# A four-layer graph network on one core: own rows added by VectorE, source counts from paired one-hots, 20 dense blocks

### What does this kernel compute?

```python
x = _layernorm(x + _L0_gnn_ref(x, ...))   # attention over 4 heads, two gathered rows per node
x = _layernorm(x + _L1_gnn_ref(x, W))     # h = x @ W; out[dst] += norm * h[src], norm from in-degrees
x = _layernorm(x + _L2_gnn_ref(...))      # twice: relu(gcn_layer); edge weights, self loops, bias
x = _layernorm(x + _L3_gnn_ref(x, W))     # h = x @ W.T; sums run the other way, out[src] += h[dst]

def gcn_layer(x, row, col, w, W, b, n):
    x = x @ W
    deg = segment_sum(w, col); dinv = rsqrt(deg)
    norm = dinv[row] * w * dinv[col]
    return segment_sum(norm[:, None] * x[row], col) + b
```

### Which lines change?

Three things change, and two constants of padding with them.

1. `ND` is 20: block 29 becomes dense. Pass two and three gather 29 x 18 = 522 chunks each and run 20 x 49 = 980 units each; pass one builds `AW` for one more block. `BORDER` and `complete` move accordingly.
2. The two identity products are gone. A new VectorE step `own`, due two chunks before a block is complete, computes `hb = H * d2 + bias`; the scaling of the sums then adds `hb` in place of the bias.
3. The 128-wide one-hots of the source counts are made two columns at a time (four instructions of 256 elements in place of one of 1024), so that neighbouring elements of a column lie 2 elements apart. The 49-wide ones stay as they were. The constant `irep` (1024 elements) becomes `irep2` (256) and `irep49` (392).

```diff
-ND = 19
+ND = 20
@@ follow_pass
+        if p > 1:
+            V_.append((max(k - 2, 0), ("own", b)))
@@ follow (VectorE)
-                    done(e.scalar_tensor_tensor(out=hbi, in0=sums(p, b), scalar=d2[:, sl], in1=b1[:, :],
-                                                op0=ALU.mult, op1=ALU.add), ("sum", 2, b))
+                elif kind == "own":
+                    w.wait_ge(L["b1" if p == 2 else "b2"], 16)
+                    rows_there(w, p, b)
+                    if i < 3:
+                        w.wait_ge(s_tr, turn_at(p + 1, 0))
+                    elif p == 2:
+                        w.wait_ge(s_tr, turn_at(3, i - 2))
+                    else:
+                        after(("sum", 3, ORDER[3][i - 3]))
+                    done(e.scalar_tensor_tensor(out=hbi, in0=H[:, b, :], scalar=d2[:, sl], in1=(b1 if p == 2 else b2)[:, :],
+                                                op0=ALU.mult, op1=ALU.add), ("own", p, b))
+                elif kind == "bias" or kind == "sum" and p == 2:
+                    after(("own", p, b))
+                    done(e.scalar_tensor_tensor(out=hbi, in0=sums(p, b), scalar=d2[:, sl], in1=hbi,
+                                                op0=ALU.mult, op1=ALU.add), ("bias", b) if p == 3 else ("sum", 2, b))
@@ degrees (VectorE)
-                done(e.tensor_tensor(ol, irep[:, :, 0:g], lof[:, c0:c0 + g].unsqueeze(1).to_broadcast([P, P, g]), ALU.is_equal))
+                for q in range(0, g, 2):
+                    g2 = min(2, g - q)
+                    done(e.tensor_tensor(column_pair(B, q)[:, :, 0:g2], irep2[:, :, 0:g2],
+                                         lof[:, c0 + q:c0 + q + g2].unsqueeze(1).to_broadcast([P, P, g2]), ALU.is_equal))
@@ degrees (TensorE)
-                    ins = e.matmul(PR[:, 0:NBK], ol[:, :, i], oh[:, :, i], start=c0 + i == 0, stop=c0 + i == EC - 1)
+                    ins = e.matmul(PR[:, 0:NBK], column_pair(B, i)[:, :, i % 2], oh[:, :, i], start=c0 + i == 0, stop=c0 + i == EC - 1)
@@ unit (TensorE)
-                if s_ == NBK - 1:
-                    rows_there(p, b)
-                    e.matmul(ps, ident[:, :], H[:, b, :], start=False, stop=False)
@@ aggregate (TensorE)
-                    if c == 0 and p > 1:
-                        rows_there(p, b)
-                        e.matmul(ps[:, 0:D], ident[:, :], H[:, b, :], start=False, stop=False)
@@ gpsimd
-                        io(irep[:, :, :], [[1, P], [0, 8]])
+                        io(irep2[:, :, :], [[1, P], [0, 2]])
+                        io(irep49[:, :, :], [[1, NBK], [0, 8]])
@@ reload (SyncE): H is loaded anew for pass three
+                w.wait_ge(s_v, max(at["own", 2, b] for b in (range(7 * r, min(7 * r + 7, NBK - 1)) if r < 7 else [NBK - 1])))
```

More of the change, by code:

```diff
@@ L46 @@
 NAW, NR = 4, 3
-FILL_B, FILL_C = 2232, 492
+FILL_B, FILL_C = 2232, 444
 class Lane:
@@ L620, in program @@
         hi, lof = sb("hi", [P, EC], BF16), sb("lof", [P, EC], BF16)
-        irep = sb("irep", [P, P, 8], BF16)
+        irep2, irep49 = sb("irep2", [P, P, 2], BF16), sb("irep49", [P, NBK, 8], BF16)
         big = [sb(f"big{i}", [P, 8 * (P + NBK)], BF16) for i in range(2)]
@@ L791, in built, with column_pair, rows_there @@
             w.wait_ge(s_v, at["bad"])
+        def column_pair(B, q):
+            return B[:, q // 2 * 2 * P:(q // 2 + 1) * 2 * P].rearrange("p (j g) -> p j g", g=2)
+        def rows_there(w, p, b):
+            if p == 2:
+                w.wait_ge(s_ev, project_of(2, b) + 1)
+            else:
+                w.wait_ge(s_h3[b // 7 if b < NBK - 1 else 7], 16)
         NORM = {0: 0, 1: 1, 3: 2, 4: 3}
@@ L1080, in follow @@
                     done(e.tensor_scalar(q2[:, b, 1:2], PA[b % 2][:, D:D + 1], 1.0, 1e-30, ALU.add, ALU.max), ("wdeg", b))
-                elif kind == "sum" and p == 2:
-                    w.wait_ge(L["b1"], 16)
-                    w.wait_ge(s_tr, turn_at(3, i - 2) if i >= 3 else turn_at(3, 0))
-                    done(e.scalar_tensor_tensor(out=hbi, in0=sums(p, b), scalar=d2[:, sl], in1=b1[:, :],
-                                                op0=ALU.mult, op1=ALU.add), ("sum", 2, b))
-                elif kind == "bias":
-                    w.wait_ge(L["b2"], 16)
-                    if i >= 3:
-                        after(("sum", 3, ORDER[3][i - 3]))
[L1090 to L1093, removed]
+                elif kind == "own":
[5 more added lines that the diff above has]
+                        w.wait_ge(s_tr, turn_at(3, i - 2))
+                    else:
+                        after(("sum", 3, ORDER[3][i - 3]))
+                    done(e.scalar_tensor_tensor(out=hbi, in0=H[:, b, :], scalar=d2[:, sl], in1=(b1 if p == 2 else b2)[:, :],
[4 more added lines that the diff above has]
+                                                op0=ALU.mult, op1=ALU.add), ("bias", b) if p == 3 else ("sum", 2, b))
                 elif kind == "rest":
@@ L1142, in degrees @@
                 g = min(8, EC - c0)
-                ol = B[:, 0:g * P].rearrange("p (j g) -> p j g", g=g)
                 oh = B[:, 8 * P:8 * P + g * NBK].rearrange("p (j g) -> p j g", g=g)
                 w.wait_ge(s_dgs, i - 1)
-                done(e.tensor_tensor(ol, irep[:, :, 0:g], lof[:, c0:c0 + g].unsqueeze(1).to_broadcast([P, P, g]), ALU.is_equal))
-                done(e.tensor_tensor(oh, irep[:, 0:NBK, 0:g], hi[:, c0:c0 + g].unsqueeze(1).to_broadcast([P, NBK, g]),
+                for q in range(0, g, 2):
+                    g2 = min(2, g - q)
+                    done(e.tensor_tensor(column_pair(B, q)[:, :, 0:g2], irep2[:, :, 0:g2],
+                                         lof[:, c0 + q:c0 + q + g2].unsqueeze(1).to_broadcast([P, P, g2]), ALU.is_equal))
+                done(e.tensor_tensor(oh, irep49[:, :, 0:g], hi[:, c0:c0 + g].unsqueeze(1).to_broadcast([P, NBK, g]),
                                      ALU.is_equal), ("degS", i))
@@ L1255, in behind_ @@
                     if b == 0:
-                        w.wait_ge(s_io, 8)
+                        w.wait_ge(s_io, 9)
                         after("keysS")
@@ L1751, in unit @@
                         w.wait_ge(s_kw, ND * NSG)
-                if s_ == NBK - 1:
-                    rows_there(p, b)
-                    e.matmul(ps, ident[:, :], H[:, b, :], start=False, stop=False)
-                rows_there(p, s_)
+                rows_there(w, p, s_)
                 w.wait_ge(s_la[n_ % NAW], 16 * (n_ // NAW + 1))
@@ L1759, in unit @@
                     ins.then_inc(s_dn, 1)
[L1761 to L1766, removed]
             def aggregate(p):
```

### Where does the old version spend its time?

The page is one execution under the profiler, slowest core; times in us unless marked ns, Lnnn a source line. Parts: engine busy times, 40 slices in busy tenths (PEclk is TensorE's granted clock), DMA queues, the critical chain, the costliest instruction groups (busy, mean ns, idle before and its releaser), DMA issues.

```text
span 3466.1 us, 56435 instructions
## 1 busy us (share of the span) xinstructions
PE 3166.1 (91%) x18013; PEld 2507.6 (72%) x18013; DVE 2315.6 (67%) x8736; ACT 1605.8 (46%) x3976; POOL 2120.0 (61%) x2076
## 2 busy tenths in 40 slices
PE   6879899998999998899999998899999997999999
PEld 5756676766667666578888887677777775888887
DVE  5657999899989899466666666466666665233333
ACT  3564555555555555344444444344444444322233
POOL 6617777777777777677777777577777772000000
PEclk9988999999999999999999999999999997999999
DMA  6335777777777777666666665766666654344443
GB/s 195 96 142 179 219 234 231 238 220 229 231 214 247 226 232 218 217 186 202 191 200 194 197 190 163 248 192 193 187 189 188 194 177 135 135 160 161 161 161 113
DMA packets 328060, 665.99 MB, mean 192 GB/s; under 512 B 62996, under 2 KB 186352, under 8 KB 327758
## 3 DMA queue, kind: packets, MB, share of 16 engines
q1 hardware_dynamic: 226478, 388.64, 33.4%
q0 software_dynamic: 99344, 271.82, 28.0%
q10 hardware_dynamic: 1936, 1.84, 0.2%
HBM read 487.50 MB, written 174.56 MB: 191 GB/s over the span
## 4 chain that ended last, share of the span: by engine, by line
PE 50%; DMA 19%; DVE 17%; POOL 6%; ACT 4%; issue 4%; POOLq 0%; SPq 0%; ACTq 0%; DVEq 0%
DMA G<-T,idx 18%; PE PS L1822 15%; PE PS L1757 10%; PE PS L1791 7%; POOL G L1880 5%; PE PS L1793 3%; PE PS L1717 3%; DVE R L1136 3%; DVE soh L1231 2%; PE PS L1685 2%; PE PS L1587 2%; ACT R L1463 2%; DVE M L1127 2%; PE PS L1588 2%; PE PS L1735 2%
## 5 line engine op out<-in xcount | busy, mean ns | idle before, releaser
L1880 POOL DMA_INDIRECT G<-T,idx x1962 | 2005.2, 1022 | 729.5 <-issue 346.2
L1757 PE MATMUL PS<-H,aw 128*128 128x256 f32 x3724 | 988.2, 382 | 0.4 <-DMA aw<-AW 0.4
L1463 ACT ACTIVATE R<-G,wD 128x256 fp32r<-128x256 f32 x1080 | 540.3, 507 | 763.4 <-DMA G<-T,idx 518.4
L1136 DVE SCALAR_TENSOR_TENSOR R<-G,wD,R 128x256 fp32r<-128x256 f32 x1080 | 523.0, 484 | 492.4 <-ACT R L1463 488.3
L1757 PEld LDWEIGHTS PS<-H,aw 128*128 128x128 f32 x3724 | 698.4, 191 | 99.5 <-DMA aw<-AW 0.8
L1791 PE MATMUL PS<-G,M 128*128 128x257 f32 x1764 | 583.2, 414 | 115.8 <-DMA G<-T,idx 54.1
L1793 PE MATMUL PS<-R,Mr 128*128 128x512 f32 x1080 | 624.0, 579 | 59.6 <-DVE R L1136 55.1
L1822 PE MATMUL PS<-HH,cr 128*128 128x512 f32 x2401 | 547.8, 390 | 7.9 <-DVE cr L1300 7.6
L1822 PEld LDWEIGHTS PS<-HH,cr 128*128 128x128 f32 x2401 | 451.0, 188 | 105.0 <-issue 8.1
L1481 ACT CAST atp<-PS 128x512 bf16<-128x512 f32 (+1 forms) x637 | 363.8, 571 | 317.4 <-PE PS L1706 310.0
L1791 PEld LDWEIGHTS PS<-G,M 128*128 128x128 f32 x1764 | 290.3, 197 | 226.7 <-DVE soh L1231 47.4
(11 more groups left out here) (230 smaller groups left out, 3612.6 us busy)
## 6 DMA issues: line engine op xcount, KB each, us to landing
aw<-AW SPq DMA_DIRECT2D x266, 448.0 KB, 3.5
AT<-atp SPq DMA_DIRECT2D x588, 128.0 KB
br<-AT SPq DMA_DIRECT2D x84, 896.0 KB, 4.8
AW<-awp SPq DMA_DIRECT2D x228, 256.0 KB
G<-T,idx POOLq DMA_INDIRECT x1962
T<-H SPq DMA_DIRECT2D x96, 128.0 KB
X<-in_x SPq DMA_DIRECT2D x8, 768.0 KB, 15.2
T<-tst SPq DMA_DIRECT2D x48, 128.0 KB, 2.7
```

Of the source, the lines that this page charges most:

```text
L1136: done(e.scalar_tensor_tensor(out=both[:, D:2 * D], in0=G[slot][:, 0:D], scalar=wD[:, b, c:c + 1], in1=both[:, 0:D].bitcast(F32), op0=ALU. ...
L1463: e.activation(R[m % NR][:, 0:D], G[slot][:, 0:D], ACT.Copy, scale=wD[:, k // NC, k % NC:k % NC + 1]).then_inc(s_rw, 1)
L1757: ins = e.matmul(ps, aw[n_ % NAW][:, s_ % 7, :], H[:, s_, :], start=s_ == 0, stop=s_ == NBK - 1)
L1880: e.indirect_dma_start(G[slot][:, 0:D], None, TAB[p][0:N, :], bass.IndirectOffsetOnAxis(ap=idx[:, k // NC, k % NC:k % NC + 1], axis=0)).th ...
```

### How fast was the old version?

| | |
|---|---|
| median of three timed runs | 3458.53 us |
| the profiled execution, its own time | 3467.95 us |
| its span in the trace | 3466.1 us |
| TensorE / weight load busy | 3166.1 / 2507.6 us (91% / 72%) |
| VectorE busy | 2315.6 us (67%) |
| ScalarE busy | 1605.8 us (46%) |
| GpSimd busy | 2120.0 us (61%) |
| mean granted TensorE clock | 0.974 |

### Did it help?

The kernel now needs 1.3% less time.

| | before | changed |
|---|---|---|
| median of the timed runs, same chip | 3460.65 us (3454.01 to 3463.32, 4 runs) | 3419.34 us (3409.18 to 3426.16, 4 runs) |
| span of the profiled execution | 3466.1 us | 3422.0 us |

The ratio is 0.987, 95% interval 0.9852 to 0.9888: 1.3% faster, by 39 to 51 us. Forecast were 3421 us and 37 us less.

What follows compares the result with a forecast made beforehand. GpSimd's gathers were taken to bound passes two and three, TensorE just behind. Terms -47.3 + 4 + 4 + 1 + 1 = -37 us took 3458.5 to 3421 us; own range 3408 to 3434, widened to 3401 to 3442.

Steps and rivals of the forecast that it cites:

- What bounds the kernel: Passes two and three: GpSimd's gathers run back to back and set their length, TensorE a near second in pass two.
- Gathers of block 29, -47.3 us: Passes two and three: 18 gathers fewer in each, saving 23.9 and 23.4 us on the path.
- rival 4: Passes two and three: something else sets their rate, so freed gathers give no time; 3458 us, chance 0.05.
- VectorE's stretching: Passes two and three: VectorE's new instructions lengthen gathers, +4 us for the count one-hots and +4 us for `own`.
- TensorE stays under the gathers: Count stretch of pass two: TensorE needs 624 us, 98% busy, against GpSimd's 634 and a little more.
- Pass one, +1 us: Pass one: building one more dense block stretches gathers by 1 us, with ends of 0 and 12 us.
- Iotas, +1 us: GpSimd's iotas: two of 256 and 392 elements replace one of 1024, +1 us, between -1 and +2.
- The signs: Passes two and three: if right, 522 gathers in 693 + 6 and 678 + 2 us, count weight loads near 97 ns.
- 1 (TensorE takes pass two): Pass two: TensorE becomes the bound and 11 us of the gain go; 3432 us, up to 3440, chance 0.20.
- 2: Passes two and three: many short VectorE instructions disturb GpSimd more than one long one; 3446 us, chance 0.11.
- 3: Passes two and three: each `own` and new one-hot holds off a gather in full, +21 us; 3479 us, chance 0.04.

Runs made afterwards that it cites:

- (2): The changed kernel with 19 dense blocks: own rows on VectorE and one-hots in pairs, but all 540 gathers; 3467.78 us, 1.0016 to the kernel before.
- (1): The kernel before with 20 dense blocks and no other edit than padding; 3436.56 us, 0.9913 to the kernel before.
- (4): The changed kernel with own rows added by TensorE's identity products again; 3431.31 us, 0.9902 to the kernel before.
- (3): The changed kernel with source-count one-hots eight columns wide again; 3415.99 us, 0.9861 to the kernel before.
- the repeat (11): The changed kernel itself run once more; 3420.43 us, 0.9887 to the kernel before.
- Experiment 9: The changed kernel with 21 dense blocks and the 49-wide one-hots laid column after column, so TensorE's moving operand is contiguous; 3379.49 us, 0.9762 to the kernel before.
- (7): The changed kernel with the own-row instruction issued three times per block, each waiting for the one before; 3435.44 us, 0.9917 to the kernel before.
- 5: The changed kernel with VectorE's source-count one-hots replaced by a one-column memset after two steps, making the counts wrong; 3406.15 us, 0.9832 to the kernel before.
- 6: The changed kernel with 21 dense blocks; 3404.05 us, 0.9828 to the kernel before.
- 10: The changed kernel with 21 dense blocks and one-hots four columns at a time; 3400.66 us, 0.9826 to the kernel before.
- 12: The changed kernel with 22 dense blocks; 3418.77 us, 0.9879 to the kernel before.

### Why was the prediction right?

**What bounds the kernel.** Right, and the experiments show it from both sides: relief of TensorE alone gives nothing (2), gathers taken away without relief give 2.4 us in pass two (1), both together give the gain. With 20 blocks pass two takes 713.2 us with neither relief (1), 706.4 with the pairs alone (4), 698.3 with the own rows alone (3), and 704.4 and 699.8 with both: the own rows are the relief that counts; the pairs show a gain, 7 us in one profile each, only where the own rows stay with TensorE.

**Gathers of block 29, -47.3 us.** Right in pass three: 25.5 us in the first profile and 23.1 in the repeat, forecast 21 net. Up to 3.4 us of that was not in the forecast. The prediction said under rival 4 that no gather waits over 0.7 us; this is true of pass two, but pass three of the kernel before has two such waits, and the changed kernel has none:

```profile
2456.81 0.95 POOL L1880 DMA_INDIRECT G<-T,idx  x1 [2.45 <-DVE R L1136]
2784.71 0.94 POOL L1880 DMA_INDIRECT G<-T,idx  x1 [1.50 <-DVE R L1136]
```

Each stands about 5 us behind a stretch in which a chunk took TensorE 0.99 us in place of 0.58. TensorE had been idle just before it (2.58 us up to 2446.24, 2.66 us up to 2775.34), and its granted clock fell to 0.50, the level of 1.2 GHz, from 2446 to 2452 us, and to 0.56 on average from 2776 to 2779 us. That the slow stretch made the gathers late fits the trace, but no run tests it.

Pass two was forecast at -17 net and gave 11.2 and 15.8, so it is the term that was over-sized, by 1 to 6 us (see VectorE's stretching).

**TensorE stays under the gathers.** Right in the sum (98% forecast, 630 of 640 us seen), mis-sized in one term. The counts were taken at 0.08 us a product, 66 us in all; they took 0.088, 73 us. I had read the weight load's 146 ns as the cost. Experiment 9 shows that the step of the moving operand was the larger part: 0.096 with both strided, 0.088 with the weights mended, 0.028 with both. There was also a slack that the working did not know: experiment 3 ran at 627 of 630 us without a late gather, so the pairs were no needed part of the cover; the own rows were (35 waits without, none with).

**VectorE's stretching.** +4 for the counts: the gathers of pass two are 0.011 us longer with pairs than with wide one-hots in one profile each (3), 5.7 us over 522, and the repeat (11) has 1.034, so between 1 and 6. +4 for `own`: 98 x 0.03 to 0.08 is 3 to 8 us (7). All together, the timed runs give 1 to 10 us (2: +0.3 to +2.9 thousandths). But the profile of experiment 2, where these edits stand alone, shows less than the 8 us forecast: the mean gather is longer by 0.004 us in pass two and 0.001 in pass three, under 3 us in all. It is with block 29 gone as well that the mean of pass two goes on from 1.023 to 1.043 and 1.034 us, 6 to 10 us more, which no term of the sum foresaw. About 2 us of that are one gather, which stands beside four VectorE instructions (lines 1266, 1267, 1269 and 1271; two of them shown):

```profile
1469.21 3.02 POOL L1884 DMA_INDIRECT G<-T,idx  x1 [0.31 <-DVE Mr L1145]
1469.32 0.58 DVE L1266 TENSOR_SCALAR tS<-keyS 128x831 int32<-128x831 int32 x1
...
1470.82 0.58 DVE L1271 CAST lof<-tS 128x831 bf16<-128x831 int32 x1
```

Its length is the 0.95 us of an undisturbed gather and the 2.08 us in which these four run. In six of the 14 profiles one gather takes 2.68 to 3.19 us there, the changed kernel's repeat among them; in the other eight, the kernel before and experiment 2 among them, the gathers beside them take 0.94 to 1.35 us and one or two of the four instructions take 0.77 to 0.82 us in place of 0.58. What decides between the two no run shows, and what the other 4 to 8 us are stays open.

**Pass one, +1 us.** Not testable: its gathers took 1193.5 us before, 1188.8 and 1184.4 in two profiles of the changed kernel, and 1201.8 in experiment 7, whose pass one is the same. That spread of 17 us is larger than what the first profile gave beyond the forecast.

**Iotas, +1 us.** The two take 2.32 us in place of 1.97.

**The signs.** The lengths named for pass two and three, 693 + 6 and 678 + 2 us, count 522 intervals between 522 gathers; with 521 they are 1.3 us less. Measured were 704.4 and 699.8, 674.2 and 676.6 us. The weight load near 97 ns did not come.

**The total.** That 3421 us lies within 2 us of the median is in part luck. Pass two gave less than forecast and pass three more, the profiled spans differ by 44.1 and 48.8 us, in part because pass one happened to be 4.7 and 9.1 us shorter, and the timed medians by 41 and 42. The 37 us forecast lie just outside the first interval (39 to 51 us) and inside that of the repeat (32 to 46).

**Rivals.** 1 (TensorE takes pass two) did not happen in the changed kernel. It happened in experiments 1, 4, 5, 6, 10 and 12, and where it did without any relief (1) it cost nearly the whole gain of pass two, 21 of 24 us, more than the 11 us that the prediction worked out for the milder case. 2 and 3 fell with the mean gather of 1.043 us and with experiments 3 and 7. 4 fell with the result.

### What carries over to other kernels?

Where two engines run at 98 and 100% of a stretch, an edit on either is worth next to nothing there alone; try the one that removes work from the first bound together with the one that makes room on the second, and look for the wait that changes its owner. Before rearranging an operand, reckon both operands of the product: here the weights were mended, while the moving side, 16 bytes from element to element, cost two thirds of each product. Read the pace of a queue from the first and last start of its instructions and its count, since it shows in which stage a gain lies, and take the profile twice: here pass two of the same kernel differed by 5 us between two profiles.

### What did the runs show of the hardware?

- A bf16 product of 49 columns takes 0.088 us from the next with its moving operand at a 16-byte step and 0.028 us contiguous. The Trainium skill (SBUF — State Buffer, "Door 1: The DMA port swizzle", the note on 16-byte cachelines) says that each access that crosses to a new 16-byte line pays a penalty. The runs agree, at three times the product. The same note lets a bf16 operand stride up to 8 elements for free; at a step of exactly 8 the runs decide against it, while a step of 2 let 128 columns pass in 0.058 us. Steps between these were not run for the moving operand.
- A GpSimd gather takes 0.984 us on average beside VectorE's ordinary work (experiment 5) and 1.034 to 1.043 us where some 1.1 us of bf16 one-hots come every five gathers; those that overlap a one-hot average 1.131. Fp32 instructions with two SBUF inputs add 0.03 to 0.08 us each. Four one-input instructions of 0.58 us in a row held one gather to 3.02 us.
- TensorE busy for 627.03 of 630 us can be on time (experiment 3) and was late at 626.70 of the same 630 (experiment 5, 39 long gaps), both 99.5%. The share does not tell the two apart, the gaps of the waiting queue do.
